# Square norms from a quadratic form instead of a squared projection, first mixer block

### What is the reference?

```python
scale = KD ** (-0.25)
q = (jnp.einsum('bsd,dhk->bshk', inputs, Wq) + bq) * scale
k = (jnp.einsum('bsd,dhk->bshk', inputs, Wk) + bk) * scale
def _phi(x, proj):
    u = jnp.einsum('bshd,md->bshm', x, proj)
    sq = 0.5 * jnp.sum(jnp.square(x), axis=-1, keepdims=True)
    return jnp.exp(u - sq) * (1.0 / np.sqrt(M)) + EPS_ATT
phi_q = _phi(q, proj)
phi_k = _phi(k, proj)
kv = jnp.einsum('bshm,bshk->bhmk', phi_k, v)
z = jnp.einsum('bshm,bhm->bsh', phi_q, phi_k.sum(axis=1))
attn = jnp.einsum('bshm,bhmk->bshk', phi_q, kv) / z[..., None]
```

### What does the change do?

In the first block the weights of the square norm are replaced. Setup now multiplies each transposed weight with itself (`squares`), and scales and splits its upper blocks (`forms`, and the matching step on VectorE). A tile multiplies by this triangular form (`form`): the products with the first half of the features take only half of the columns. VectorE multiplies the outcome with the node features, sums it, and adds the constant term; ScalarE's squares and its negation are gone from this block. The split of EB now comes ahead of that of the features. The second block stays as it is.

```diff
+                        def squares(k):
+                            for o in range(DT):
+                                for h in range(2):
+                                    for c_ in range(2):
+                                        last = pe.matmul(bank[6 + o][:, h * D:h * D + (o + 1) * P], WTs[k][:, 2 * h + c_, o * P:(o + 1) * P],
+                                                         WTs[k][:, 2 * h + c_, 0:(o + 1) * P], start=(c_ == 0), stop=(c_ == 1))
+                            last.then_inc(set_pe, 1)
...
+                        features("k", 0)
+                        if first:
+                            squares("k")
+                        pe.wait_ge(set_a, SA(g) + 1)
+                        features("q", 2)
                         turn("v", 4, wv_in, 16 * (g + 1))
+                        if first:
+                            pe.wait_ge(w_hi, 4 * g + 2)
+                            pe.wait_ge(set_v, SV(g) + 5)
+                            squares("q")
...
+                    def form(to, par, B, high, low):
+                        for n, (x_, w_, k) in enumerate(((xtm, high, 1), (xtm, high, 0), (xtm, low, 1), (xtm, low, 0), (xtl, high, 0), (xtl, high, 1))):
+                            if n == 4:
+                                pe.wait_ge(xtl_full, done(B))
+                            if k:
+                                last = pe.matmul(to[0:R, :], one_pass(x_[:, par, k, :]), one_pass(w_[:, k, :]), start=(n == 0), stop=(n == 5), skip_group_check=True)
+                            else:
+                                pe.matmul(halves(to[0:R, :])[:, :, 0, :], one_pass(x_[:, par, k, :]), one_pass(halves(w_[:, k, :])[:, :, 0, :]),
+                                          start=False, stop=False, skip_group_check=True)
+                        return last
...
-                                products(bank[0], par, B, WH, WL).then_inc(pj_full, 1)
+                                (form if first else products)(bank[0], par, B, WH, WL).then_inc(pj_full, 1)
...
+                    def forms(to, as_):
+                        for o, b_ in ((0, 0), (1, 0), (1, 1)):
+                            last = act.activation(as_(halves(to[:, o, :])[:, :, b_, :]), halves(bank[6 + o][:])[:, :, b_, :], ACT.Copy, scale=QF[o, b_])
+                        return last
...
                                 if not (isinstance(t, int) and t == T - 1):
                                     stage(t + 1, 1 - par, B + 1)
-                                act.wait_ge(nsq_full, done(B))
+                                if first:
+                                    act.wait_ge(pj_used, done(B))
+                                else:
+                                    act.wait_ge(nsq_full, done(B))
...
+                            if first and not last_(t):
+                                v.wait_ge(pj_full, done(B))
+                                for h in range(2):
+                                    form = bank[0][0:R, h * D:(h + 1) * D - 1]
+                                    last = v.scalar_tensor_tensor(out=form, in0=form, scalar=1.0, in1=row(XN, t)[:, 0:D - 1], op0=ALU.mult, op1=ALU.mult,
+                                                                  accum_out=sq[:, par, h:h + 1])
+                                last.then_inc(nsq_full, 1)
+                                v.wait_ge(nsq_full, done(B))
+                                v.scalar_tensor_tensor(out=nsq[:, par, :], in0=sq[:, par, :], scalar=-1.0, in1=bank[0][0:R, D - 1::D], op0=ALU.mult, op1=ALU.subtract).then_inc(pj_used, 1)
...
                                 v.wait_ge(eh_full, done(B - g * T))
+                                v.tensor_tensor(one_pass(EBL[:, par, :]), EB[:, par, :], EBH[:, par, :], ALU.subtract)
                                 v.tensor_copy(one_pass(XH[:, par, 0:D + 1]), row(XN, t)).then_inc(xh_full, 1)
                                 v.wait_ge(xh_full, B - g * T + 1)
-                                v.tensor_tensor(one_pass(XL[:, par, 0:D + 1]), row(XN, t), XH[:, par, 0:D + 1], ALU.subtract)
-                                v.tensor_tensor(one_pass(EBL[:, par, :]), EB[:, par, :], EBH[:, par, :], ALU.subtract).then_inc(el_full, 1)
+                                v.tensor_tensor(one_pass(XL[:, par, 0:D + 1]), row(XN, t), XH[:, par, 0:D + 1], ALU.subtract).then_inc(el_full, 1)
```

More of the change, by code:

```diff
@@ L762, in mixer_block @@
                 last_ = lambda t: isinstance(t, int) and t == T
-                SV, SA, SPE = 6, 2, 7
+                SV, SA, SPE = (lambda g, a_=a_, b_=b_: a_ * g if first else 2 * a_ + b_ * (g - 2) for a_, b_ in ((7, 6), (3, 2), (9, 7)))
+                more_ = 1 if first else 0
+                QF = {(0, 0): SCALE ** 2 / 2, (1, 0): SCALE ** 2, (1, 1): SCALE ** 2 / 2}
+                halves = lambda ap: ap.rearrange("p (h b c) -> p h b c", h=2, b=2)
                 @block.sync
@@ L791, in _ @@
                     for g in (g0, g0 + 1):
-                        sp.wait_ge(set_pe, SPE * g + 1)
-                        sp.wait_ge(k_split, g + 1)
+                        sp.wait_ge(set_pe, SPE(g) + 1)
+                        if not first:
+                            sp.wait_ge(k_split, g - 1)
                         sp.dma_start(WS["v"][:], head_cols(Wv, g)).then_inc(wv_in, 16)
@@ L887, in turn, with features @@
                             last.then_inc(set_pe, 1)
[L888 to L892, removed]
+                        turn("k", 0, set_v, SV(g) + 1)
+                        turn("q", 2, set_v, SV(g) + 2)
+                        def features(k, to):
                             for o in range(DT):
@@ L895, in setup @@
                                     for c_ in range(2):
-                                        last = pe.matmul(bank[2 * i_ + o][:, h * D:(h + 1) * D], WTs[k][:, 2 * h + c_, o * P:(o + 1) * P],
+                                        last = pe.matmul(bank[to + o][:, h * D:(h + 1) * D], WTs[k][:, 2 * h + c_, o * P:(o + 1) * P],
                                                          projT[:, c_, :], start=(c_ == 0), stop=(c_ == 1))
                             last.then_inc(set_pe, 1)
+                        def squares(k):
[5 more added lines that the diff above has]
+                            last.then_inc(set_pe, 1)
+                        pe.wait_ge(set_v, SV(g) + 3)
+                        features("k", 0)
[3 more added lines that the diff above has]
+                        features("q", 2)
                         turn("v", 4, wv_in, 16 * (g + 1))
+                        if first:
+                            pe.wait_ge(w_hi, 4 * g + 2)
+                            pe.wait_ge(set_v, SV(g) + 5)
+                            squares("q")
                         pe.wait_ge(wp_in, 16 * (g + 1))
-                        pe.wait_ge(set_v, SV * g + 4)
+                        pe.wait_ge(set_v, SV(g) + 4)
                         for h in range(2):
@@ L907, in setup @@
                         last.then_inc(set_pe, 1)
-                        pe.wait_ge(set_v, SV * g + 5)
-                        pe.wait_ge(set_a, SA * g + 2)
+                        pe.wait_ge(set_v, SV(g) + 5 + more_)
+                        pe.wait_ge(set_a, SA(g) + 2)
                         for h in range(2):
@@ L916, in setup @@
                         last.then_inc(set_pe, 1)
-                        pe.wait_ge(set_v, SV * g + 6)
+                        pe.wait_ge(set_v, SV(g) + 6 + more_)
+                        if first:
+                            pe.wait_ge(set_a, SA(g) + 3)
                     def finish_keys(g):
@@ L1035, in _ @@
                             act.sem_inc(s_, 2)
+                    def forms(to, as_):
+                        for o, b_ in ((0, 0), (1, 0), (1, 1)):
+                            last = act.activation(as_(halves(to[:, o, :])[:, :, b_, :]), halves(bank[6 + o][:])[:, :, b_, :], ACT.Copy, scale=QF[o, b_])
+                        return last
                     def setup(g):
                         act.wait_ge(u2_full, done(2 * g * T - 1))
-                        act.wait_ge(set_v, SV * g + 1)
-                        act.activation(one_pass(WH[:]), WS["k"][:], ACT.Copy).then_inc(w_hi, 1)
-                        act.wait_ge(set_pe, SPE * g + 2)
+                        if not first:
+                            act.wait_ge(set_v, SV(g) + 1)
+                            act.activation(one_pass(WH[:]), WS["k"][:], ACT.Copy).then_inc(w_hi, 1)
+                        act.wait_ge(set_pe, SPE(g) + 2)
                         for h in range(2):
@@ L1044, in setup @@
                         last.then_inc(set_a, 1)
-                        act.wait_ge(set_pe, SPE * g + 3)
+                        act.wait_ge(set_pe, SPE(g) + 3)
                         for o in range(DT):
@@ L1048, in setup @@
                         last.then_inc(w_hi, 1)
-                        act.wait_ge(set_pe, SPE * g + 5)
+                        if first:
```

(43 more changed lines are left out.)

### Where does the old version spend its time?

How to read it: one execution, slowest core, us unless ns; L and a number is a source line. 1 busy time by engine, 2 the same in 40 slices (tenths; PEclk the granted TensorE clock), 3 DMA queues, 4 the chain that set the end, 5 groups by cost and what they waited for, 6 DMA issues and landing times. The chain is left out here.

```text
span 2064.6 us, 35015 instructions
## 1 busy us (share of the span) xinstructions
PE 1711.9 (83%) x8845; PEld 1384.9 (67%) x8846; DVE 1265.7 (61%) x3257; ACT 847.7 (41%) x2367; POOL 950.3 (46%) x1061
## 2 busy tenths in 40 slices
PE   1803997998997997799999989998999794629996
PEld 0602675786776887588777777886666582628885
DVE  4685454554444556666667665666767798636775
ACT  1420563663664661333333422332333254625552
POOL 0205777777777700366645554775454200331222
PEclk9956998999998998799999999999999897559998
DMA  3074112111111101122232237226222360473420
GB/s 83 10 148 107 22 31 60 28 26 25 29 31 20 26 25 42 41 79 84 82 102 71 74 93 196 84 84 146 67 66 66 93 124 16 109 209 121 141 86 23
DMA packets 150897, 153.25 MB, mean 74 GB/s; under 512 B 72421, under 2 KB 124066, under 8 KB 150838
## 3 DMA queue, kind: packets, MB, share of 16 engines
q1 hardware_dynamic: 107396, 84.00, 15.6%
q0 software_dynamic: 41760, 67.94, 13.7%
q10 hardware_dynamic: 1684, 0.65, 0.1%
HBM read 123.35 MB, written 32.44 MB: 75 GB/s over the span
## 5 line engine op out<-in xcount | busy, mean ns | idle before, releaser
L843 POOL DMA_INDIRECT GACC<-sj_dram,idxT x416 | 413.4, 994 | 135.2 <-issue 135.2
L1205 DVE TENSOR_TENSOR GACC<-bank,GACC 125x265 f32 x416 | 179.7, 432 | 224.1 <-PE bank L947 133.2
L947 PE MATMUL bank<-RSB,PD 128*125 128x265 f32 x832 | 236.2, 402 | 24.5 <-DVE GACC L1205 24.3
L854 POOL DMA_INDIRECT G1B<-ft_dram,sidxB x208 | 212.8, 1023 | 88.4 <-issue 47.2
L854 POOL DMA_INDIRECT G0B<-ft_dram,sidxB x208 | 206.2, 991 | 94.1 <-issue 53.2
L947 PEld LDWEIGHTS bank<-RSB,PD 128*125 128x125 f32 x832 | 150.3, 190 | 85.5 <-DVE GACC L1205 58.6
L1085 ACT ACTIVATE WqTB<-bank 125x256 f32<-125x256 f32 x200 | 74.8, 379 | 237.5 <-PE bank L955 237.5
L1085 ACT ACTIVATE WqTA<-bank 125x256 f32<-125x256 f32 x200 | 74.9, 380 | 137.3 <-PE bank L955 135.2
L1219 DVE TENSOR_REDUCE GACC<-bank 128x96 f32 (+1 forms) x104 | 26.7, 257 | 167.8 <-PE bank L940 167.8
L1095 ACT ACTIVATE WqTB<-bank,nsqB 125x256 f32<-125x256 f32 x200 | 83.8, 470 | 93.3 <-PE bank L955 93.3
L1972 POOL DMA_INDIRECT out_dram<-O,ids x32 | 34.4, 1074 | 188.6 <-DVEq L2132 181.3
(11 more groups left out here) (536 smaller groups left out, 4813.3 us busy)
## 6 DMA issues: line engine op xcount, KB each, us to landing
RBA<-rel_dram SPq DMA_DIRECT2D x104, 125.0 KB
buf_dram<-ZB SPq DMA_DIRECT2D x32, 257.0 KB, 8.4
W1e<-in_L_ffn_w_dram SPq DMA_DIRECT2D x8, 1024.0 KB, 7.1
W2e<-in_L_ffn_w_dram SPq DMA_DIRECT2D x8, 1024.0 KB, 11.0
GACC<-sj_dram,idxT POOLq DMA_INDIRECT x416
BR<-buf_dram POOLq DMA_DIRECT2D x8, 516.0 KB, 7.0
BE<-buf_dram SPq DMA_DIRECT2D x8, 512.0 KB, 4.4
G0B<-ft_dram,sidxB POOLq DMA_INDIRECT x208, 2.8
```

Source lines behind the costliest of these rows:

```text
L843: pool.indirect_dma_start(out=SJ[:, u, :], out_offset=None, in_=sj_dram, in_offset=bass.IndirectOffsetOnAxis(ap=idxT[:, u:u + 1], axis=0)) ...
L854: pool.indirect_dma_start(out=G[par][:, k, :], out_offset=None, in_=ft_dram, in_offset=bass.IndirectOffsetOnAxis(ap=sidx[:, par, k:k + 1], ...
L947: pe.matmul(bank[6 + k % 2][0:R, 0:265], OH[:, par, k, :], RS[:, par, k, :], start=True, stop=True).then_inc(o_full, 1)
L1205: v.tensor_tensor(acc, bank[6 + k % 2][0:R, 0:265], acc, ALU.add).then_inc(o_used, 1)
```

### How fast was the old version?

| what | value |
|---|---|
| median of three runs | 2063.91 us |
| the profiled execution, its own time | 2066.19 us |
| its span in the trace | 2064.6 us |
| PE, DVE, ACT busy over the span | 1711.9, 1265.7, 847.7 us |
| key tiles, 275 to 300 us: PE, DVE, ACT busy | 25.00, 13.45, 15.80 us, granted clock 1.00 |
| query tiles, 400 to 425 us: PE, DVE, ACT busy | 25.00, 13.41, 16.94 us, granted clock 1.00 |
| one key tile, from the start of its feature product to that of the next (277.76 to 282.30) | 4.54 us |
| start to start of two products with 512 columns, two matmuls each (401.40 to 401.86) | 0.46 us |
| start to start of single matmuls with 258 columns (404.13 to 404.25) | 0.12 us |
| key tile: EBH on ACT (280.36); XH, XL, EBL on DVE (281.14 to 282.49) | 0.63; 1.35 us |
| setup: mean of one float32 matmul with 256 columns (projT, WkT) | 458 ns |

### Did it help?

Faster: a run takes 0.71% less time than it did.

The changed kernel takes 2051.13 us (median of four runs, 2050.57 to 2054.2), beside 2064.22 us for the kernel before: a ratio of 0.9929, 95% interval 0.9913 to 0.9944. It is faster by 13 us, where slower by 7 was forecast.

The account below looks back on a forecast made before the run. The prediction took TensorE as the limit until chains through VectorE's norm held the tiles: +5 us for query tiles, -5 for key tiles and +8 for the setups gave +8 us, so 2071 us, range 2043 to 2087.

Parts of the forecast that it names:

- TensorE bounds the tiles: Where the change acts, TensorE is the limit, busy without a gap in key and query tiles at the full granted clock.
- the halving takes 0.33 us off its tile: Three matmuls with half the columns take about 0.12 instead of 0.23 us each; alone, 33 us over 100 tiles.
- a key tile would be held at 4.4 us by a ring through the norm on VectorE: Key tiles: norm, exponential, EBH, three splits and hand-overs take about 4.4 us against 4.54 before; -5 us over 50.
- The hand-overs: Key tiles: the hand-overs in the chain of norm, exponential, EBH and splits take 0.3 us.
- the query tiles would be held at 5.05 us by transposes, PT, PTH, PTL, norm and exponential: Query tiles: this chain takes 5.05 us, where transposes followed each other after 4.99; +5 us over 50.
- the setups cost 8 us: Each of two setups gains two sets of float32 self-products on TensorE, about +4 us each, +8 us together.
- The price of the self-products: Setup: two sets, 8 matmuls at up to 0.458 us, some 5.5 us in both on TensorE.
- the share that was to fall into TensorE's idle time: Setup: the self-products run partly in TensorE's idle time, so some 5.5 us cost only about 4 per setup.
- The rival named in the prediction: VectorE's norm hides behind the feature product, TensorE stays the limit, about 2039 us; chance of faster by over 0.2%: 0.30.

### Why was the prediction wrong?

**The cause of the outcome.** The change makes the kernel 13 us faster because the norm's product takes fewer columns on TensorE, which sets the pace of the key tiles and of every second query tile. The columns alone, in the kernel before, gave 24 us (2039.15 against 2063.57 us). All of the change but the columns lost 10 us (2073.29 against 2063.57 us). The new setup costs 11 us: with the old one in its place the kernel took 2039.92 us against 2051.13. Where the norm is taken from the product, on VectorE or on ScalarE, makes no difference that these runs resolve (2039.92 against 2039.15 us).

**That TensorE bounds the tiles and that the halving takes 0.33 us off its tile: right for the key tiles and every second query tile, wrong for the other query tiles.** The forecast took it from a TensorE that showed as busy without a gap, and the slow query tiles showed so too while another chain held them (below). Key tiles went from 4.53 to 4.19 us. The Trainium skill, "TensorE: Matmul & The Clock Gate", section "Wait — 56ns, not 53.3ns?", has matmuls start N ÷ 2.4 GHz plus about 2.5 ns apart at the high clock; as an estimate from it, three matmuls cut from 512 to 256 columns give 0.32 us, and the trace, at a granted clock of 1.00, shows 0.34.

**That a key tile would be held at 4.4 us by a ring through the norm on VectorE, so that 50 tiles give only 5 us: wrong, the main miss.** They gave 15.3 us (7.5 and 7.8). A ring here is a chain of steps that leads back to its start one tile later. From the exponential through EBH, the three splits and the next norm it measures 3.87 us in the changed kernel, where these steps and their hand-overs were counted as 4.4. It fits under TensorE's 4.19 us, and the exponential waits for the feature product (283.34) and not for the norm (done at 283.00). The largest part of the miss is the norm, 1.05 us where 1.3 were counted: the forecast took two reductions at about 0.5 us and a short one, end to end, but the second starts 0.34 us after the first. The hand-overs were counted as 0.3 and are 0.07 us up to the norm. With the norm left on ScalarE the key tiles take the same 4.18 to 4.22 us.

**That the query tiles would be held at 5.05 us by transposes, PT, PTH, PTL, norm and exponential, and lose 5 us: wrong in the mechanism and in the sign.** They gained 5.1 us. This ring measures 4.45 us from the transposes to the end of the exponential, and in the faster tiles the next transposes come 0.10 to 0.15 us later: about 4.58 us, not 5.05. So it is as long as the faster tiles, but it does not set them: with the norm on ScalarE the exponential is done some 0.5 us ahead of the transposes, and the tiles take the same 4.58 and 5.18 us. What holds the slow tile is another ring. It goes through the transposes, PT, PTH and PTL and then through TensorE's own queue, which from the end of PTL takes 1.95 us to come to the next transposes inside a round of its loop, and 2.46 us over the end of it. Before the change the tile over the loop's end already took 2.47 us for this and 5.18 us in all, so it could gain nothing; the other tile had 0.33 us of slack and went from 4.87 to 4.58 us. With four tiles in a round of TensorE's loop only every fourth tile took 5.18 us, and the kernel took 2045.45 us. With VectorE's norm put ahead of PTL, PTL came later, and the kernel took 2089.81 us, although the exponential no longer waited for the norm.

**That the setups cost 8 us: right in kind, too small.** They cost 11 us by the run with the old setup. The price of the self-products was right: each set takes 2.8 us (2.78 for the keys, 2.79 for the queries), two to a setup, where 5.5 us were counted. The step that failed is the share that was to fall into TensorE's idle time, 1.5 us of a setup. Nearly nothing did: in the first setup TensorE goes from its first transposes (190.70) to its last group of products (208.88) in 18.18 us, before in 12.93 (190.26 to 203.19), and has no gap in either.

**The sum.** +5 for the query tiles, -5 for the key tiles and +8 for the setups made 2071 us. The first two terms were rounded roughly: 5.05 against 4.99 us is 3 us over 50 tiles, and 4.4 against 4.54 is 6 to 7 us, so the forecast's own figures give about 2069. The traces have about -5, -15 and +10 up to the end of the block, about -10. The remaining 3 to 5 us (3 by the medians, 5.3 in the two profiles) are not in the changed code. They lie behind the block, where the two profiles differ in the granted clock: in two stretches of 35 us, at 1025 and 1410 us before and 10 us earlier after, it was 0.85 before and 0.95 after, and the changed kernel comes out of them 2.6 and 2.4 us further ahead. Why the clock fell for a shorter time there is open. No term of the forecast stood for this. The rival named in the prediction, the norm in the shadow of the feature product and TensorE as the limit throughout at 2039 us, was right for the key tiles; in the query tiles the exponential waits for the norm, and every second one is held by the queue's ring.

### What carries over to other kernels?

When a profile shows an engine without a gap, a cut in its work is worth its full size until the nearest ring binds, and a ring can bind already without a gap to show for it, so measure the slack of each ring in the trace and do not build it from summed durations; here operations that followed each other on VectorE overlapped (two reductions started 0.34 us apart), and the ring with them came out at 3.87 us where 4.4 were counted. Count an engine's own queue as a member of the ring: behind a wait it still has to issue what lies between that wait and the instruction that closes the ring, loads of registers and the end of a loop included. Before moving an operation ahead of another on one engine, look at which of the two a queue waits for: here PTL was the one that mattered.

### What did the runs show that was not expected?

- Idle time that the profile puts down to "issue" can be a stretch of the engine's queue with an almost fixed length: from PTL's end to the transposes 1.94 to 2.00 us inside a round and 2.43 to 2.51 over the loop's end, in the changed kernel and in the one with the norm ahead of PTL, the first and last tiles of a phase left out. The end of the loop is 0.5 us of it. In the key tiles, which have the same loop and the same register loads, nothing of it shows (4.19 and 4.20 us in turn, TensorE busy for 25.00 of 25 us). What the 0.5 us are made of was not tried.
- Moving the register loads from the top of the tile to the front of the edge matmuls moved the gap with them and cost 4 to 6 us (2056.79 us, 8.6 below its kernel before, where the changed kernel with 2051.13 us was 13.1 below).
- A reduction with an accumulated sum on VectorE shows as two instructions, 445 and 141 ns, but a pair of them took 0.86 us (from 406.66 to the end of the second read at 407.52), not 1.17. The Trainium skill, "VectorE: DVE Perf Modes", section "Two Vector instructions with no wait between them", says that an operation which also writes out its accumulator is two instructions; the trace agrees, with 152 of each in 440 us.
- Part of a difference between two kernels can be the clock of code that neither changed. In the stretch of the second block around 1040 us, TensorE has idle times of 1.88 and 1.38 us and then sixteen matmuls that took 6.48 us before the change and 5.12 after, at a granted clock of 0.85 and 0.95 over 35 us. With four tiles in a round of TensorE's loop, and with the columns at full width, that stretch was at 0.85 again and nothing was gained there; in the four other changed kernels that were profiled it was at 0.95, with 2.4 to 2.7 us gained. Executions of one kernel differ with it too: with the columns at full width those at a mean clock of 0.915 took 2069 us and those at 0.907 took 2076 to 2077.
